# Edge attention: float32 weighted sums of two heads in the column halves of TensorE, spread over four units

## What was changed

`v` is kept in float32, unsplit, and so are the turned probabilities. `pT` has room for four units (two tiles, two heads) and there are two such sets. A group g is now four units. A group's weighted sums are float32 matmuls of 64 columns, head 0 into partitions 0 to 63 of `psU` and head 1 into 64 to 127; a chunk x has one for each head. Their ten chunks are cut in QUARTERS (3, 3, 2, 2), and one part follows the transposes of each of the next group's four units. Nothing has to be added any more: `turn_back` is two transposes. ScalarE copies piece 0 of the turned probabilities, VectorE pieces 1 and 2, and nothing is subtracted. The messages of a group are spread over the units after the next group. The core of the diff:

```diff
@@ -1263,12 +1262,7 @@
-                dve.tensor_tensor(v_row[:, t % 2, :], psV[:, t % 2, :], bv[:, :], ALU.add).then_inc(s["vout"], 1)
-                dve.drain()
-                rows = v_row[:, t % 2, :].rearrange("p (h d) -> p h d", h=HEADS)
-                dve.tensor_copy(v[:, t, :, 0, :], rows)
-                dve.drain()
-                dve.tensor_tensor(v[:, t, :, 1, :], rows, v[:, t, :, 0, :], ALU.subtract)
+                dve.tensor_tensor(v[:, t, :], psV[:, t % 2, :], bv[:, :], ALU.add).then_inc(s["vout"], 1)
...
+QUARTERS = [(0, 3), (3, 6), (6, 8), (8, NT)]
...
-        prob, pT = sb("prob", [P, 2, NP]), sb("pT", [P, 2, NT, 2, P], F32R)
+        prob, pT = sb("prob", [P, 2, NP]), sb("pT", [P, 2, NT, 2, 2, P])
...
                 if n:
-                    pe.wait_ge(s["rest"], 3 * n - 2 + piece)
+                    pe.wait_ge(s[f"copied{piece}"], n)
...
-            def sums(g, piece):
-                m, t, h = unit(2 * g)
-                a, z = THIRDS[piece]
-                pe.wait_ge(s["rest"], 6 * g + 4 + piece)
-                if piece == 0 and g:
-                    pe.wait_ge(s["both"], g)
+            def sums(g, part):
+                m = unit(4 * g)[0]
+                a, z = QUARTERS[part]
+                if part == 0:
+                    for piece in range(3):
+                        pe.wait_ge(s[f"copied{piece}"], 4 * g + 4)
+                    if g:
+                        pe.wait_ge(s["both"], g)
                 for x in range(a, z):
-                    for part in range(2):
-                        mm = pe.matmul(psU[:, 0:2 * P], v[:, x, 2 * m + h, :, :].rearrange("p a d -> p (a d)"),
-                                       pT[:, part, x, :, :].rearrange("p t n -> p (t n)"),
-                                       start=x + part == 0, stop=x + part == NT)
+                    for h in range(2):
+                        mm = pe.matmul(psU[64 * h:64 * h + 64, 0:2 * P], v[:, x, (2 * m + h) * 64:(2 * m + h + 1) * 64],
+                                       pT[:, g % 2, x, h, :, :].rearrange("p t n -> p (t n)"), start=x == 0, stop=x == NT - 1)
...
+            def turn_back(g):
                 pe.wait_ge(s["both"], g + 1)
                 if g:
-                    pe.wait_ge(s["msg"], 2 * g)
+                    pe.wait_ge(s["msg"], 4 * g)
                 for b in range(2):
-                    mm = pe.matmul(psM[:, 64 * b:64 * b + 64], both[:, b, :], fold[:, :], start=True, stop=True)
+                    mm = pe.transpose(psM[:, b * P:(b + 1) * P], both[:, b, :], c.ident[:, :])
...
+                g = n // 4
+                for piece in range(3):
+                    turn(n, piece)
+                if n % 4 == 0 and g >= 2:
+                    turn_back(g - 2)
+                if g:
+                    sums(g - 1, n % 4)
                 if n + 2 < UNITS:
                     score(n + 2)
...
             lowest(0)
-            lowest(1)
             for n in range(UNITS):
-                rest(n, 0)
-                rest(n, 1)
-                if n + 2 < UNITS:
-                    lowest(n + 2)
-                rest(n, 2)
-                if n % 2:
-                    shares(n // 2)
+                if n + 1 < UNITS:
+                    lowest(n + 1)
+                keep_turned(n, 1)
+                keep_turned(n, 2)
+                if n % 4 == 3:
+                    shares(n // 4)
...
             for n in range(UNITS):
-                g = n // 2
-                high(n, 0)
-                high(n, 1)
-                if n % 2 == 0 and g:
-                    keep_sums(g - 1)
+                g = n // 4
+                if n % 4 == 0 and g >= 2:
+                    keep_sums(g - 2)
+                if n % 4 and g >= 2:
+                    lo, hi = ((0, 1), (1, 2), (2, 4))[n % 4 - 1]
+                    message(g - 2, lo, hi)
+                keep_turned(n)
                 if n + 1 < UNITS:
                     exponent(n + 1)
-                if n % 2 and g:
-                    message(g - 1)
-                high(n, 2)
-            keep_sums(UNITS // 2 - 1)
-            message(UNITS // 2 - 1)
+            for g in (UNITS // 4 - 2, UNITS // 4 - 1):
+                keep_sums(g)
+                message(g, 0, 4)
```

More of the change, by code:

```diff
@@ L1288, in stage_edge_attention @@
         q, k = sb("q", [P, 4, P], F32R), sb("k", [P, 2, 2, 2, NP], F32R)
-        prob, pT = sb("prob", [P, 2, NP]), sb("pT", [P, 2, NT, 2, P], F32R)
-        low, den, rden = sb("low", [P, 2]), sb("den", [P, 4]), sb("rden", [P, 4])
-        both, fold = sb("both", [P, 2, P]), sb("fold", [P, 64])
+        prob, pT = sb("prob", [P, 2, NP]), sb("pT", [P, 2, NT, 2, 2, P])
+        low, den, rden = sb("low", [P, 2]), sb("den", [P, 8]), sb("rden", [P, 8])
+        both = sb("both", [P, 2, P])
         psS, psT, psU, psM = ps("psS", [P, 3 * D]), ps("psT", [P, 3, D]), ps("psU", [P, D]), ps("psM", [P, D])
-        names = ("score", "low", "exp", "turned", "high", "rest", "sums", "both", "folded", "msg", "rden", "pad", "fold", "ahead",
+        names = ("score", "low", "exp", "turned", "copied0", "copied1", "copied2", "sums", "both", "back", "msg", "rden", "pad", "ahead",
                  "q0", "q1", "q2", "q3", "k0", "k1", "log0", "log1", "log2", "log3")
@@ L1394, in _ @@
+                if g:
+                    sums(g - 1, n % 4)
                 if n + 2 < UNITS:
                     score(n + 2)
-                if n % 2:
[L1397 to L1402, removed]
+            turn_back(UNITS // 4 - 2)
+            for part in range(4):
+                sums(UNITS // 4 - 1, part)
+            turn_back(UNITS // 4 - 1)
@@ L1418, in lowest, with keep_turned @@
                                          in1=low[:, n % 2:n % 2 + 1], op0=ALU.is_lt, op1=ALU.mult).then_inc(s["low"], 1)
[L1420 removed]
+            def keep_turned(n, piece):
                 a, z = THIRDS[piece]
[L1422 to L1424 removed]
+                m, tile, h = unit(n)
+                dve.wait_ge(s["turned"], 3 * n + piece + 1)
+                dve.tensor_copy(pT[:, n // 4 % 2, a:z, h, tile % 2, :], psT[:, piece, 0:(z - a) * P].rearrange("p (a n) -> p a n", n=P))\
+                    .then_inc(s[f"copied{piece}"], 1)
             def shares(g):
[L1427 to L1429 removed]
+                four = slice(g % 2 * 4, g % 2 * 4 + 4)
+                dve.wait_ge(s["exp"], 4 * g + 4)
+                dve.tensor_scalar(den[:, four], den[:, four], 1e-30, None, ALU.max)
                 dve.drain()
                 if g >= 2:
[L1432 to L1435 removed]
+                    dve.wait_ge(s["msg"], 4 * g - 4)
+                dve.reciprocal(rden[:, four], den[:, four]).then_inc(s["rden"], 1)
             dve.wait_ge(s["pad"], 1)
             lowest(0)
[L1438 removed]
             for n in range(UNITS):
[L1440 to L1446 removed]
+                if n + 1 < UNITS:
[4 more added lines that the diff above has]
+                    shares(n // 4)
         @block.scalar
@@ L1596, in stage_attention @@
         sb = lambda n, s: st.enter_context(c.nc.sbuf_tensor(n, s, F32))
-        heads = st.enter_context(c.nc.sbuf_tensor("v", [P, NT, HEADS, 2, D // HEADS], F32R))
+        heads = sb("v", [P, NT, D])
         with ExitStack() as early:
```

52 lines of the change are left out of this document (17 added, 35 removed).

## What the kernel has to compute

```python
scores = jnp.einsum('ehd,ehd->eh', Q[receivers], K[senders]) * scale
smax = jax.ops.segment_max(scores, receivers, num_segments=n_nodes)
ex = jnp.exp(scores - smax[receivers])
denom = jax.ops.segment_sum(ex, receivers, num_segments=n_nodes)
att = ex / denom[receivers]
out = jax.ops.segment_sum(att[:, :, None] * V[senders], receivers, num_segments=n_nodes)
```

## Baseline

| | |
|---|---|
| time, median of 3 runs | 2265.46 us (2265.28 to 2266.74) |
| the profiled execution: its own time | 2273.55 us |
| its span | 2271.8 us |
| TensorE busy in the span | 1956.3 us (86%) |
| VectorE busy | 1392.1 us (61%) |
| ScalarE busy | 800.4 us (35%) |
| GpSimd busy | 773.3 us (34%) |
| edge attention, from its first transposes to its last message | 1448.2 to 1792.5 us |

### One profiled run, no edit

One profiled execution on the slowest core, in us unless ns is written; L12 is line 12 of the kernel. 1 busy time (PEld: TensorE's weight loads), 2 busy tenths in 40 slices (PEclk: granted clock), 3 DMA queues, 4 the chain that ended last, 5 costly groups with the idle time before them and its releaser, 6 DMA issues. The chain is left out here.

```text
span 2271.8 us, 31704 instructions
## 1 busy us (share of the span) xinstructions
PE 1956.3 (86%) x10158; PEld 1136.7 (50%) x10163; DVE 1392.1 (61%) x3965; ACT 800.4 (35%) x1923; POOL 773.3 (34%) x849
## 2 busy tenths in 40 slices
PE   7997887988987987977688979699999884999997
PEld 4343443343433443332145434488888644777675
DVE  5883498898898898898661253478787633111111
ACT  0011244444444444333222220377777420222221
POOL 0000377777777777777400000111111000221221
PEclk9998999998998999999898989899999995999999
DMA  4001399999999999999810370733522142333451
GB/s 154 12 29 72 140 393 405 396 398 404 398 403 398 396 402 400 391 396 395 323 56 1 118 245 0 222 108 114 146 94 85 36 190 84 107 110 111 113 183 28
DMA packets 142942, 480.32 MB, mean 211 GB/s; under 512 B 16606, under 2 KB 17278, under 8 KB 142560
## 3 DMA queue, kind: packets, MB, share of 16 engines
q0 software_dynamic: 99952, 353.16, 41.2%
q1 hardware_dynamic: 42864, 125.60, 16.8%
HBM read 446.58 MB, written 32.11 MB: 211 GB/s over the span
## 5 line engine op out<-in xcount | busy, mean ns | idle before, releaser
L489 POOL DMA_INDIRECT m_ring<-in_table,m_rows_at x640 | 652.1, 1019 | 257.5 <-issue 142.0
L854 PE MATMUL m_acc<-m_ring,m_diag 64*64 64x512 f32 x2560 | 423.9, 665 | 129.9 <-ACT m_diag L663 129.8
L549 DVE CUSTOM_DVE_ANT_0 m_ring<-m_ring,m_coming,m_part 128x512 f32<-128x512 f32 x640 | 442.6, 748 | 42.8 <-DMA m_ring<-in_table,m_rows_at 33.1
L854 PEld LDWEIGHTS m_acc<-m_ring,m_diag 64*64 64x64 f32 x2560 | 132.8, 144 | 385.9 <-ACT m_diag L663 293.2
L663 ACT ACTIVATE m_diag<-m_eye,m_inner 128x64 f32<-128x64 f32 x640 | 222.0, 347 | 278.6 <-DVE m_inner L549 278.3
L1931 PEld LDWEIGHTS e_psU<-e_rowsT,x_w 128*128 128x128 f32 x1472 | 170.7, 195 | 14.2 <-issue 14.2
L1931 PE MATMUL e_psU<-e_rowsT,x_w 128*128 128x128 f32 x1472 | 171.1, 278 | 2.9 <-DMA x_w<-in_we 1.8
L1423 DVE TENSOR_TENSOR a_pT<-a_psT,a_pT 128x512 fp32r<-128x512 f32 (+1 forms) x240 | 139.9, 598 | 40.2 <-ACT a_pT L1458 37.5
L1940 PE MATMUL e_psY<-x_w,e_hT 128*128 128x512 f32 x368 | 161.7, 592 | 0.0
L1458 ACT ACTIVATE a_pT<-a_psT 128x512 fp32r<-128x512 f32 (+1 forms) x240 | 122.7, 528 | 97.4 <-PE a_psT L1357 97.4
L1332 POOL DMA_DIRECT2D a_q<-qk_parts x80 | 43.1, 540 | 295.5 <-PE a_psS L1346 295.1
(11 more groups left out here) (330 smaller groups left out, 2729.2 us busy)
## 6 DMA issues: line engine op xcount, KB each, us to landing
x_w<-in_we SPq DMA_DIRECT2D x16, 2048.0 KB, 10.7
xnT<-edge_log_counts SPq DMA_DIRECT2D x40, 640.0 KB, 3.9
m_ring<-in_table,m_rows_at POOLq DMA_INDIRECT x640, 6.4
qk_parts<-p_parts SPq DMA_DIRECT2D x32, 320.0 KB, 4.1
a_k<-qk_parts SPq DMA_DIRECT2D x32, 320.0 KB, 9.5
edge_log_counts<-p_log_cnt SPq DMA_DIRECT2D x10, 640.0 KB, 6.2
a_q<-qk_parts POOLq DMA_DIRECT2D x80, 64.0 KB, 2.1
edge_counts<-cnt SPq DMA_DIRECT2D x10, 320.0 KB, 2.2
```

Source lines behind the costliest of these rows:

```text
L489: pool.indirect_dma_start(ring[:, slot, :], None, ins["table"], bass.IndirectOffsetOnAxis(rows_at[:, h, k:k + 1], 0)).then_inc(s_land[slot ...
L549: dve.tensor_tensor_reduce(ring[:, slot, 0:D], ring[:, slot, 0:D], coming[:, t % 2, :], part[:, b, k:k + 1], 0.0, ALU.mult, ALU.add, inner ...
L854: mm = pe.matmul(acc[to, i, :], diag[rows, h % 2 * TOPK + k, :], ring[rows, nth % RING, D:2 * D], start=h == 0 and k < 2, stop=h == HEADS ...
```

## On the chip

Change in run time: -1.5%.

| | before | changed |
|---|---|---|
| time, median (each 4 runs) | 2266.1 us | 2233.3 us |
| ratio | | 0.9852, interval 0.9827 to 0.9876 |
| measured once more, in five rounds | 2269.0 us | 2229.1 us |
| ratio | | 0.9825, interval 0.9803 to 0.9846 |
| the profiled execution: its own time | 2273.55 us | 2237.73 us |

The change gains 33 to 40 us, where 43 were forecast; the time of 2233.3 lies inside the range that was given.

A forecast was written before the change was run, and what follows sets the result against it. TensorE, busy 308 of 338 us, was taken as the bound; 13.0 + 275.3 (74 units of 3.72) + 3.45 gave 291.8 us against 337.9, the end +3.2, net -43: 2222.5 us, range 2202 to 2246.

The forecast's parts named there:

- The sums: Float32 matmuls of both heads' column halves run side by side, loads hidden: 0.43 us a chunk, 1.07 us a unit.
- The serial halves: Rival at L1365: column halves run one after the other, 0.86 us a chunk, 2306 us in all; chance 0.11.
- The exposed loads: Rival: weight loads of the column halves show, one a step 2243 us, two 2262 us; chance 0.10.
- The switch: TensorE's change between 128x128 and 128x64 around the sums: 0.14 us in, 0.19 out, 0.33 a unit.
- Turning back: Two transposes of 0.11 us for four units, 0.06 us a unit in place of 0.11.
- The period: TensorE's own sum for one unit in the steady stage, 3.72 us, against 4.28 before.
- the chain of 3.45: Score result, VectorE's lowest, ScalarE's exponential, up to the transposes: 3.45 us, to fit in one period with 0.27 to spare.
- The start: The stage's first four units, which have no sums, take 3.25 us each, 13.0 us together.
- the forecast's loop over `psS`: In units without sums the single bank psS holds the period: score, lowest and waits, 3.25 us.
- The end: From the stage's last transposes to its last message: 9.6 us against 6.4 before, +3.2.
- The sum: Stage up to the last transposes 291.8 us against 337.9, end +3.2, net -43 us; profiled execution 2230.6 us.

The follow-up runs named there:

- full_width: Changed kernel with each sums chunk as one 128-wide matmul for both heads, using only head 0's probabilities; stretch 280.0 us, 2229.6 us in one execution.
- score_first: Changed kernel with the score of unit n+2 issued ahead of turning back and the sums; stretch 291.0 us, 2227.4 us, ratio 0.9818.
- one_set: Changed kernel with one set of pT and a group's ten chunks in one lump behind its fourth unit's transposes; stretch 372.9 us, 2313.3 us in one execution.
- pairs: Changed kernel with the sums ordered as two chunks of head 0, then two of head 1; 2234.0 us in one execution.
- heads_apart: Changed kernel with all chunks of head 0 ahead of those of head 1 within each part of the sums; stretch 314.9 us, 2248.6 us in one execution.

## Looking back

### Why the prediction was right, and where it was off

**The sums.** The step on which all rested, that column halves run side by side with their loads hidden, was right to the digit. The two heads start 7 ns apart, each pair of instructions follows the last by 0.2155 us, a chunk is 0.43. The ten chunks that stand alone take 1751.93 to 1756.47, 4.54. Of that 0.16 is the modelled end of the last instruction (0.379 long, at a pace of 0.2155), so 4.38, for 4.3 forecast. L854 was the right row: it shared rows and columns with its neighbours in float32. The serial halves would have shown 8.6. The exposed loads would have shown 4.8 to 5.3. On this the Trainium skill, "TensorE: Matmul & The Clock Gate", Part 3, The mechanism, says in its list of what overlaps that a load is hidden only behind matmuls of another row group (the text above that list also lets a load go into a background weight buffer). Here both halves take all 128 rows, and the loads of L1365 are hidden in all steps but the first of a part. So the rule by row groups isn't borne out by this trace.

**The switch.** Forecast 0.33 a unit, from two other shapes. In the timeline: ten transposes to sums 1605.53 to 1606.71, 1.18, of which 1.09 are the transposes; sums to score 1.45, of which 1.29 are three chunks; score 1.26. In, out and the score together are 0.09 + 0.16 + 1.26 = 1.51, and 0.14 + 0.19 + 1.17 = 1.50 was forecast. The sum is better than its parts: going in was 0.05 too dear, the way out with the score 0.06 too cheap, and the two cancel by luck. full_width shows 0.33 to 0.35 a unit from the other side.

**Turning back.** 4.17 - 3.89 = 0.28 for a group, 0.07 a unit, forecast 0.06.

**The period, the first mis-sized term.** Forecast 3.72, measured 3.76 in the steady pattern and 3.775 as the mean of 74 steps; 4 us over the stage. The forecast's "This must fit in one period ... with 3.72 it does, by 0.27" compared the chain of 3.45 with the mean unit. But units aren't alike: those with two chunks last 3.46, and there the chain is as long as the unit. And the chain isn't always 3.45 (its terms add up to 3.43). It was read from one unit with h = 1, in which VectorE began the lowest 0.04 after the score. In the kernel before, a unit with h = 0 stands a little ahead of it, and there it is 0.15 (1599.53 + 1.41 = 1600.94, to 1601.09), as in all such units:

```profile
1599.53 1.41 PE L1346 MATMUL a_psS<-a_k,a_q 128*128 128x512 f32 x6
...
1601.09 1.46 DVE L1413 CUSTOM_DVE_ANT_0 a_prob<-a_psS,xnT 128x1250 f32<-128x1250 f32 x1 [0.48 <-PE a_psS L1346]
```

So the chain that ends ahead of a unit with h = 0 is 3.54 to 3.56. In the changed kernel it decides the fourth unit of each group:

```profile
1609.62 1.46 DVE L1404 CUSTOM_DVE_ANT_0 a_prob<-a_psS,xnT 128x1250 f32<-128x1250 f32 x1 [1.26 <-PE a_psS L1341]
...
1613.19 1.46 DVE L1404 CUSTOM_DVE_ANT_0 a_prob<-a_psS,xnT 128x1250 f32<-128x1250 f32 x1 [0.94 <-PE a_psS L1341]
...
1614.93 1.34 ACT L1441 ACTIVATE a_prob<-a_prob,a_low 128x1250 f32<-128x1250 f32 x1 [0.80 <-DVE a_low L1408]
...
1616.41 1.08 PEld L1352 LDWEIGHTS a_psT<-ident,a_prob 128*128 128x128 f32 x10 [0.19 <-ACT a_prob L1441]
```

VectorE starts 0.04 after the score of 1608.16 + 1.42, and 0.14 after that of 1611.62 + 1.43; the load at 1616.41, like the one at 1601.36, waits for the exponential, and the unit takes 3.53 and not 3.46. ScalarE's copy of `psU` and its messages have no part in it, as it waited 0.80 for `low` there. That is 0.02 of the 0.04; the rest is rounding in the terms above. score_first takes this wait away: 3.69. A chain must be held against the shortest unit that it passes, not against the mean, and read from every kind of unit.

**The start, the second.** Four units without sums were to take 13.0 and took 13.75: 3.64, 3.42, 3.29, 3.40. 3.29 is the forecast's loop over `psS` (3.25), and 3.40 is the same loop with VectorE's 0.11 for h = 0. The first unit ran in great part at the lower level of the clock (1.2 GHz), its ten transposes over 2.34 us instead of 1.31:

```profile
1452.20:1454.90 2.70, 2.70 (x13) 2.45 (x12) 2.25 (x5) 1.19 (x2) 0.54 (x1) 0.51 1.04 246
```

The changed kernel's second profile has 3.57, 3.28, 3.29, 3.40, so 0.2 of the 0.75 is scatter.

**The end.** Forecast 9.6 from the last transposes, +3.2. Measured 1748.75 to 1758.36, 9.6.

**The sum.** 291.8 + 9.6 forecast for the stage, 296.5 + 9.6 measured: 38 us gained there and not 43. The profiled execution was to take 2230.6 and took 2237.7: 4.7 of the 7.1 are the stretch, 4.1 the later start (1452.2 for 1448.2), and 1.7 are given back behind the stage (last section). The second profiled execution, which started at 1445.8, took 2232.6. The forecast took 8.1 us off for what a profiled run has above the median of three; over nine runs the median before was 2269.0, and the profiled run only 4.5 above it. Taken as a ratio the forecast was 0.981, and the two measurements, 0.9852 and 0.9825, have 0.981 just below or inside their intervals (0.9827 to 0.9876 and 0.9803 to 0.9846).

**Where the gain came from.** Not from less work for TensorE: its own need rose from 3.65 to about 3.74 a unit (the 3.76 less the 0.02 of waiting), since float32 sums in halves save only 0.13 on two rounded ones (1.07 against 1.20) and the switch eats more than that. It came from the waits, 0.63 a unit before and 0.02 now. one_set parts the edit in one way: with the halves in a lump the stage is 35 us longer than before, and spreading them over units of another group with a second set is worth 77. It doesn't show that the halves are needed. The other way to part it, the rounded sums of before, full width, spread in the same manner, was not run; TensorE's own need of 3.65 would be lower there, but VectorE would still have to subtract every piece.

**Left open.** Why the transposes' start differs by more than 6 us between executions, in the unchanged stages ahead. Whether the old rounded sums gain as much when they are spread, and whether rounded column halves would be faster than float32 ones, was not tried.

### What to carry to other kernels

When an engine at 90% waits a little in every turn, the wait is ended by giving it work whose inputs were ready a turn ago, and that takes a second buffer. Here the new form of the sums without the second buffer lost 35 us. Work that fills half of the array's columns costs nothing extra if its partner is issued no more than two float32 matmuls behind, but each change between half and full width cost a third of a microsecond here for the round trip, so such work belongs in as few and as large lumps as the waits allow. Hold a dependency chain against the shortest turn of a pattern, and measure it in each kind of turn.

### What the runs showed of the hardware

The two column halves overlap only when the second one's matmul is close behind in the queue: past one float32 matmul of the other half it started 7 ns after the first (the changed kernel), past two 13 ns (pairs), past three 0.49 us (heads_apart). Starts are thus not in the order of issue: in heads_apart head 1's first instruction begins at 1490.541, before head 0's fourth (1490.751). The Trainium skill, "TensorE: Matmul & The Clock Gate", Part 3, The mechanism, has matmuls start and end strictly in their order; these starts don't bear that out for two column halves.

The granted clock just after the stage. Before the change it was 0.69 there (windows, columns as above),

```profile
1794.50:1800.00 5.50, 5.31 (x10) 2.38 (x11) 0.00 (x0) 1.91 (x3) 0.00 (x0) 0.69 0.34 95
```

after it 1.00,

```profile
1760.30:1766.00 5.70, 5.46 (x16) 2.78 (x17) 1.55 (x3) 1.95 (x3) 0.00 (x0) 1.00 0.35 93
```

In the 8 us ahead of it TensorE was busy for 5.24 us before, and in the last 9.5 us of the changed stage for 7.42. The next stage, which the change does not touch, took 1.8 us less with it (60.9 and 59.1 us from the last message to the first matmul of the stage behind it). That the change brought this about is not shown, as each program was profiled once or twice. It is not a plain matter of that stretch, as score_first was busy for 7.67 of the 10 us ahead and had 0.79 behind them:

```profile
1747.00:1755.00 8.00, 7.33 (x22) 3.99 (x23) 1.59 (x3) 2.48 (x3) 0.00 (x0) 0.79 0.28 69
```
